# A four-part transformer kernel: an expert choice made earlier, a split of h made one part earlier, and a rotation moved to one engine

## The diff under test

- Six batches' experts are chosen ahead of the copy of the logits in retention's last iteration on VectorE, instead of seven behind it; the chooser in the gelu part takes two batches instead of one.
- The two parts of h share one buffer, `c.h_parts`, in the gelu part and in attention. The head of attention's batch 0 is rounded on ScalarE behind its last gelu, and the rest is taken on VectorE ahead of the last accumulation. The gated rows of batch 7 are written to that batch's place in `c.hT_store`, and their add to x stands in attention's first iteration.
- GpSimd's `times_cos` is gone. VectorE multiplies with cosines and sines in one instruction, into two products. The features of q and k are put in order by halves on the host (even ones first in each head), with their weights, biases and tables, so a turned pair lies 8 elements apart; the add is two instructions, one for each half.

```diff
-        chooser = Chooser(c, ctx, "gate", range(B - 1))
+        chooser = Chooser(c, ctx, "gate", range(B - 2))
...
                         if x_left:
                             moments_x(b + 2)
+                    if final:
+                        chooser.coefficients(dve)
                     if not first:
                         keep_logits(b - 1)
...
                 iteration(B - 1, final=True)
-                chooser.coefficients(dve)
                 moments_2(B - 1, (2, 3))
                 update_x(B - 1)
...
-        chooser = Chooser(c, ctx, "e0_gate", range(B - 1, B))
+        chooser = Chooser(c, ctx, "e0_gate", range(B - 2, B))
-        h_parts, coef = sb("h_parts", [P, 2, KC, S], F32R), sb("coef", [P, NT, E])
+        h_parts, coef = c.h_parts, sb("coef", [P, NT, E])
...
                 iteration(B - 1, final=True)
+                act.wait_ge(next_done, 1)
+                act.wait_ge(up_done, E * B)
+                nc.scalar.activation(h_parts[:, HEAD], c.hT[:, :, 0, :], ACT.Identity).then_inc(head_done, 1)
...
+                def rest_of_coming_h():
+                    dve.wait_ge(head_done, B + 1)
+                    nc.vector.tensor_tensor(h_parts[:, REST], c.hT[:, :, 0, :], h_parts[:, HEAD].bitcast(F32),
+                                            ALU.subtract).then_inc(h_split, 1)
...
+                        if e == E - 1 and final:
+                            rest_of_coming_h()
                         accumulate(b, e)
...
-                    gate_rows(b)
+                    gate_rows(b, rows_by_token(c, B - 1) if final else y[:])
...
                 iteration(B - 1, final=True)
-                update_x(B - 1)
...
-        qk, turned, rotated = (c.early[:, n].rearrange("p (u n) -> p u n", u=2) for n in range(3))
+        qk = c.early[:, 0].rearrange("p (u n) -> p u n", u=2)
+        products = c.early[:, 1:3].rearrange("p u (c n) -> p u c n", c=2)
...
-                def times_cos(b, t):
-                    if t >= 2 or not is_first(b):
-                        pool.wait_ge(rot_done, NT * b + t - 1)
-                    pool.wait_ge(qk_scaled, NT * b + t + 1)
-                    nc.gpsimd.tensor_tensor(heads_of(rotated[:, t % 2, :]), heads_of(qk[:, t % 2, :]),
-                                            cos[:, t, :].unsqueeze(1).broadcast_to([P, 2 * H, HD]),
-                                            ALU.mult).then_inc(cos_done, 1)
...
-                        if t == 0:
-                            pe.wait_ge(h_split, b + 1)
+                        if t == 0 and b:
+                            pe.wait_ge(h_split, b)
...
                     dve.wait_ge(qk_scaled, NT * b + t + 1)
-                    src = qk[:, buf, :].rearrange("p (h d two) -> p h d two", two=2, d=HD // 2)
-                    to = turned[:, buf, :].rearrange("p (h d two) -> p h d two", two=2, d=HD // 2)
-                    sines = sin[:, t, :].rearrange("p (d two) -> p d two", two=2)
-                    for i in range(2):
-                        last = nc.vector.tensor_tensor(to[:, :, :, i], src[:, :, :, 1 - i],
-                                                       sines[:, :, i].unsqueeze(1).broadcast_to([P, 2 * H, HD // 2]),
-                                                       ALU.mult)
-                    last.then_inc(sin_done, 1)
+                    nc.vector.tensor_tensor(products[:, buf].rearrange("p c (h d) -> p c h d", d=HD),
+                                            heads_of(qk[:, buf, :]).unsqueeze(1).broadcast_to([P, 2, 2 * H, HD]),
+                                            cos_sin[:, t].unsqueeze(2).broadcast_to([P, 2, 2 * H, HD]),
+                                            ALU.mult).then_inc(multiplied, 1)
...
-                    cosines, sines = (heads_of(v[:, buf, :]).unsqueeze(2).broadcast_to([P, 2 * H, 2, HD])
-                                      for v in (rotated, turned))
-                    nc.vector.tensor_tensor(twice(b, t).rearrange("p (h u d) -> p h u d", u=2, d=HD), cosines, sines,
-                                            ALU.add).then_inc(rot_done, 1)
+                    cosines, sines = (products[:, buf, n].rearrange("p (h i d) -> p h i d", i=2, d=HD // 2) for n in range(2))
+                    to = twice(b, t).rearrange("p (h u i d) -> p h u i d", u=2, i=2, d=HD // 2)
+                    for i in range(2):
+                        last = nc.vector.tensor_tensor(
+                            to[:, :, :, i], cosines[:, :, i].unsqueeze(2).broadcast_to([P, 2 * H, 2, HD // 2]),
+                            sines[:, :, 1 - i].unsqueeze(2).broadcast_to([P, 2 * H, 2, HD // 2]), ALU.add)
+                    last.then_inc(rot_done, 1)
...
                         update_x(p)
+                    else:
+                        nc.vector.tensor_tensor(c.x[:, B - 1], c.x[:, B - 1], rows_by_token(c, B - 1), ALU.add
+                                                ).then_inc(last_x_done, 1)
                     keep_quad(b, 1)
...
-                rest_of_h(0)
                 dve.wait_ge(tables_loaded, N_TABLES)
```

More of the change, by code:

```diff
@@ L1416, in attention_part @@
         norm, norm_last = Norm(c, ctx, "at_norm", eps[:]), Norm(c, ctx, "at_norm_last", eps[:])
-        (last_rows_done, last_turned, last_h_done, last_squares_done, last_kept) = (
-            c.sem("at_" + n) for n in "last_rows_done last_turned last_h_done last_squares_done last_kept".split())
-        h_parts = sb("h_parts", [P, 2, KC, S], F32R)
-        qk, turned, rotated = (c.early[:, n].rearrange("p (u n) -> p u n", u=2) for n in range(3))
+        (last_x_done, last_rows_done, last_turned, last_h_done, last_squares_done, last_kept) = (
+            c.sem("at_" + n) for n in "last_x_done last_rows_done last_turned last_h_done last_squares_done last_kept".split())
+        h_parts = c.h_parts
+        qk = c.early[:, 0].rearrange("p (u n) -> p u n", u=2)
+        products = c.early[:, 1:3].rearrange("p u (c n) -> p u c n", c=2)
         wide = sb("wide", [P, 2, QUAD * S])
@@ L1594, in _ @@
                 place_values(0, 0, early=True)
-                for t in range(NT):
-                    times_cos(0, t)
                 iteration(0, 0, False, True, early=True)
@@ L1696, in output_by_feature @@
                         pe.wait_ge(qk_scaled, NT * (b + 2) + 2)
-                    transposes(nc.tensor, c, a_ps, rows_by_token(b)).then_inc(oT_done, 1)
+                    transposes(nc.tensor, c, a_ps, rows_by_token(c, b)).then_inc(oT_done, 1)
                 def project(b, *ts):
@@ L1713, in next_by_feature @@
                     pe.wait_ge(xn_done, b + 1)
-                    transposes(nc.tensor, c, a_ps, rows_by_token(b)).then_inc(xT_done, 1)
+                    transposes(nc.tensor, c, a_ps, rows_by_token(c, b)).then_inc(xT_done, 1)
                 def route(b, bank):
@@ L1727, in last_by_feature @@
                     pe.wait_ge(last_rows_done, 1)
-                    transposes(nc.tensor, c, a_ps, rows_by_token(B - 1)).then_inc(last_turned, 1)
+                    transposes(nc.tensor, c, a_ps, rows_by_token(c, B - 1)).then_inc(last_turned, 1)
                 def sum_last_squares():
@@ L1827, in head_of_h @@
                 def head_of_h(b):
-                    if not is_first(b):
-                        act.wait_ge(c.start, 1)
-                        act.wait_ge(qk_done, NT * b)
+                    act.wait_ge(c.start, 1)
+                    act.wait_ge(qk_done, NT * b)
                     nc.scalar.activation(h_parts[:, HEAD], c.hT[:, :, b, :], ACT.Copy).then_inc(head_done, 1)
@@ L2007, in update_x @@
                     dve.wait_ge(x_biased, b + 1)
-                    nc.vector.tensor_tensor(c.x[:, b], c.x[:, b], rows_by_token(b), ALU.add).then_inc(x_done, 1)
+                    nc.vector.tensor_tensor(c.x[:, b], c.x[:, b], rows_by_token(c, b), ALU.add).then_inc(x_done, 1)
                 def moments(b):
@@ L2866, in rope_tables @@
     sign = np.where(np.arange(HD) % 2 == 0, -1.0, 1.0)
-    return tuple(np.ascontiguousarray(v.astype(np.float32).reshape(NT, P, HD).transpose(1, 0, 2))
-                 for v in (np.cos(emb), np.sin(emb) * sign))
+    cos, sin = (v.astype(np.float32).reshape(NT, P, HD // 2, 2).transpose(1, 0, 3, 2) for v in (np.cos(emb), np.sin(emb) * sign))
+    both = np.stack([cos, sin[:, :, ::-1]], axis=2)
+    return np.ascontiguousarray(both.reshape(P, NT, 2, HD))
 def kernel(**inputs):
```

59 lines of the change are left out of this document (27 added, 32 removed).

## The computation

```python
# layer 0: retention, then eight gelu experts, two of them chosen per token
sig = sigmoid(h @ W_ret + b_ret); ret = 0.5*sig + 0.5*ret_before     # a scan over tokens
h1 = layernorm(h + ret); out = layernorm(h1 + gelu(h1 @ W1 + b1) @ W2 + b2)
gates = softmax(h @ gate_w); top2 = top_k(gates, 2)                   # the choice of experts
y_e = gelu(h @ w1[e] + b1[e]) @ w2[e] + b2[e]                         # weighted with the two gates
# layer 1: attention with a rotation, then a shared and eight routed silu experts
q, k = rms_norm(h) @ q_w.T + q_b, rms_norm(h) @ k_w.T + k_b           # 16 heads of 16
x1, x2 = x[..., ::2], x[..., 1::2]                                    # the rotation of q and k
x_rot = stack([-x2, x1], axis=-1).reshape(x.shape)
q = q * cos + x_rot * sin
weights = sigmoid(q @ k.T / 4); weights /= sum(weights); attn = (weights @ v) @ o_w.T + o_b
```

## Baseline

| | |
|---|---|
| median of 3 runs | 1590.48 us (1588.34 to 1591.08) |
| profiled execution | 1593.44 us, its span 1591.7 us |
| TensorE busy | 1456.8 us (92%) |
| VectorE busy | 1135.3 us (71%) |
| ScalarE busy | 932.2 us (59%) |
| GpSimd busy | 412.3 us (26%) |
| mean granted clock of TensorE | 0.963 |

### One profiled run, no edit

How to read it: one execution, slowest core, us unless ns; L and a number is a source line. 1 busy time by engine, 2 the same in 40 slices (tenths; PEclk the granted TensorE clock), 3 DMA queues, 4 the chain that set the end, 5 groups by cost and what they waited for, 6 DMA issues and landing times. The chain is left out here.

```text
span 1591.7 us, 29222 instructions
## 1 busy us (share of the span) xinstructions
PE 1456.8 (92%) x10406; PEld 1167.0 (73%) x10406; DVE 1135.3 (71%) x2334; ACT 932.2 (59%) x1174; POOL 412.3 (26%) x414
## 2 busy tenths in 40 slices
PE   6899999868999986899999999878999999999998
PEld 4688888757888874454455545447889999999987
DVE  4667777658878876646876786545667877878768
ACT  2466666424555543757766776744347777777752
POOL 1132232330100012221243243323213333333320
PEclk9899999969999996989999999989999999999999
DMA  8000000210000000040000000102338888888864
GB/s 278 1 1 0 0 0 0 80 42 1 0 0 0 0 4 24 14 149 2 1 22 19 19 29 14 66 19 70 124 121 232 232 236 231 236 232 232 237 154 158
DMA packets 65871, 130.52 MB, mean 82 GB/s; under 512 B 8665, under 2 KB 39170, under 8 KB 65282
## 3 DMA queue, kind: packets, MB, share of 16 engines
q1 hardware_dynamic: 51490, 110.39, 22.4%
q0 software_dynamic: 14304, 19.15, 5.8%
HBM read 97.51 MB, written 32.00 MB: 81 GB/s over the span
## 5 line engine op out<-in xcount | busy, mean ns | idle before, releaser
L1837 ACT ACTIVATE at_wide<-at_sc_ps 128x2048 f32<-128x2048 f32 x128 | 240.5, 1879 | 105.2 <-PE at_sc_ps L1662 102.3
L52 PE MATMUL e_gate_ps<-e_h_parts,e_w 128*128 128x256 f32 (+1 forms) x1128 | 178.4, 306 | 9.0 <-DVE e_w L2555 5.9
L2296 POOL DMA_INDIRECT sums<-e_y,e_row_ids x78 | 121.6, 1559 | 247.4 <-ACT e_y L2501 229.4
L2555 DVE TENSOR_TENSOR e_w<-early,e_w 128x1024 fp32r<-128x1024 f32 x123 | 147.1, 1223 | 42.6 <-ACT e_w L2437 42.6
L52 PE MATMUL e_up_ps<-e_h_parts,e_w 128*128 128x256 f32 (+1 forms) x1128 | 176.2, 304 | 0.0
L52 PEld LDWEIGHTS e_gate_ps<-e_h_parts,e_w 128*128 128x128 f32 x1128 | 156.0, 194 | 17.1 <-DVE e_w L2555 6.1
L52 PEld LDWEIGHTS e_up_ps<-e_h_parts,e_w 128*128 128x128 f32 x1128 | 156.1, 194 | 8.2
L1676 PE MATMUL at_o_ps<-at_wide,at_v_ones 128*32 128x512 f32 x1024 | 138.2, 612 | 0.2 <-issue 0.2
L2392 PE MATMUL e_down_ps<-e_w,e_hidden 128*128 128x256 f32 x936 | 128.0, 286 | 1.0 <-DVE e_hidden L2604 1.0
L2437 ACT ACTIVATE e_w<-early 128x1024 fp32r<-128x1024 f32 x123 | 125.1, 1048 | 2.4 <-DMA early<-in_experts 2.4
L1662 PE MATMUL at_sc_ps<-at_qT,at_kT 32*128 32x512 f32 x1024 | 95.9, 449 | 29.9 <-ACT at_wide L1837 28.0
(11 more groups left out here) (354 smaller groups left out, 2718.2 us busy)
## 6 DMA issues: line engine op xcount, KB each, us to landing
early<-in_experts SPq DMA_DIRECT2D x123, 512.0 KB, 4.7
e_rows_in<-slots SPq DMA_DIRECT2D x39, 272.0 KB, 3.4
sums<-shared SPq DMA_DIRECT2D x17, 256.0 KB, 3.3
x<-in_L_attn_x SPq DMA_DIRECT2D x8, 512.0 KB, 9.7
gate<-gates SPq DMA_DIRECT2D x4, 1024.0 KB, 4.7
slots<-shared SPq DMA_DIRECT2D x15, 272.0 KB, 3.3
out<-x SPq DMA_DIRECT2D x7, 512.0 KB, 3.5
e_sums<-sums SPq DMA_DIRECT2D x4, 512.0 KB, 4.8
```

The lines of the kernel that those rows point to most:

```text
L52: last = pe.matmul(out, left(i), right(j), start=n == 0, stop=n == len(steps) - 1)
L1837: nc.scalar.activation(wide[:, u % 2, :], sc_ps[:].rearrange("p n s -> p (n s)"), ACT.Sigmoid, scale=float(HD) ** -0.5).then_inc(sig_done, 1)
L2296: pool.indirect_dma_start(c.sums_dram[:, :], bass.IndirectOffsetOnAxis(ap=row_ids[:, j % 2, t:t + 1], axis=0), y[:, j % 2, t, :], None, co ...
L2555: nc.vector.tensor_tensor(w[:, buf, REST, q], raw[:, q], w[:, buf, HEAD, q].bitcast(F32), ALU.subtract).then_inc(w_split, 1)
```

## Measured

The edit saved 0.96% of the run time.

The changed kernel takes 1577.43 us, the median of 4 runs (1575.14 to 1577.57), beside 1590.78 for the kernel before (4 runs): a ratio of 0.9904, with a 95% interval of 0.9892 to 0.9916. Timed once more with the experiments it came to 0.9908 (0.9894 to 0.9921). That is 13.4 us less by the two medians, whose quotient is 0.9916, and up to 15.3 us by the ratios. The forecast was 1574.0, 16.6 less, with a range of 1567 to 1583.

A forecast was written before the change was run, and what follows sets the result against it. TensorE was taken as the bound inside attention, with VectorE holding it up at three places. The terms -5.2 + 1.1 - 3.4 - 2.1 - 7.0 = -16.6 us gave 1576.8 profiled, 1574 us as median, range 1567 to 1583.

The forecast's parts named there:

- The choice moved up: End of retention: choosing six batches earlier lets the last statistics start at 329.7 instead of 334.94, -5.2 us.
- The later choice: End of the gelu part's first iteration: choosing two batches there takes 1.1 us more, all on the path, +1.1 us.
- The first h split ahead: Between gelu experts and attention: TensorE starts attention at 594.4 instead of 597.84, -3.4 us.
- Rotation ahead of the iterations: Batch 0's four token tiles at attention's start, a stretch bound by VectorE: shorter rotation, -2.1 us.
- Rotation in the iterations: Seven attention iterations preparing a next batch: q and k come 1.1 us earlier in each, -7.0 us.
- The 2.7 us of "issue": TensorE waits inside attention, ahead of transposes, counted with the q and k waits among 8.3 us the rotation can remove.
- The lock bit: Attention: GpSimd's add to x slips between the half adds; 2 us, 1576, within the forecast; at worst 14 us, 1588, chance 0.04.
- Short runs: Rotation: short runs of elements, not GpSimd, slow VectorE's instructions; +22 us, 1613; chance 0.04.
- The clock did not stay up: Attention's start: rival that the shorter pause keeps TensorE at 2.4 GHz, 3 us more gained, 1571; chance 0.08.
- No other wait took the place: Attention iterations: rival that sigmoid waits replace the 7.0 gain, -9.6, 1581; chance 0.14 together with early choice held up.
- the 3 us that would have shown it: Attention: sign of a wrong forecast, TensorE's waits for the sigmoids growing by more than 3 us.
- From the profile to the median: Whole kernel: last step, taking the median of runs as 2.96 us below the profiled execution, 1576.8 to 1574 us.

The follow-up runs named there:

- Experiment 6: Changed kernel with the gelu part's choice for two batches cut into four pieces at places where VectorE waits; 1570.29 us, ratio to before 0.9873.
- 1: Kernel before with only the choice of experts split into six and two batches and moved up; ratio to before 0.9979.
- 4: Kernel before with only the h parts of the gelu part and attention in one buffer allocated ahead, no instruction changed; ratio to before 1.0003.
- experiment 9: Kernel before without GpSimd's products with the cosines, VectorE's two sine products left as they were; 1584.86 us.
- 8: Kernel before with 1728 unused bytes a partition allocated ahead of the gelu part's h parts; run once for its profile, no time to compare.
- 3: Kernel before with only both rotation products on VectorE and their tables; ratio to before 0.9955.
- 7: Changed kernel with the second choice's buffers allocated behind hidden instead of ahead of it, no instruction changed; ratio to before 0.9906.
- experiment 10: Changed kernel with GpSimd again multiplying by the cosines for batches 0 and 1, into a buffer nobody reads; 1580.33 us, ratio to before 0.9938.

## Afterwards

### Why the prediction was right, step by step

The reasons held, and the sum of 16.6 was 1.3 to 3.2 us too large. That it came out so near is in part luck: the largest term was too large by 4 us, and gains that no term names make up for part of it.

- *The choice moved up, -5.2.* The pause behind retention's last product went from 11.79 to 6.54 us, -5.25, in every kernel with the early choice. The first profile showed only 3.4 of it because of the slow narrow tile (2.05 us), which is not the change's.
- *The later choice, +1.1.* 3.91 - 2.84 = 1.07, and its work takes 5.55 us (5.6 forecast). Not in the sum, since it was there before: the half clock behind the pause. Experiment 6 took both away and got 5 us.
- *The first h split ahead, -3.4.* The pause fell by 3.68. The subtraction (588.48 to 589.70) lies beside TensorE's last product, which ends at 589.51; the moved update of x ran at 645.19 for 1.21 us, with 1.75 us of idle time left behind it.
- *Rotation ahead of the iterations, -2.1.* 27.12 to 24.93 in the second profile, -2.2, with first products of nearly the same length (4.62 and 4.31); between the split alone and the changed kernel, both with first products of 5.46 us, 27.95 to 26.04, -1.9.
- *Rotation in the iterations, -7.0.* This is the term that was mis-sized, in two ways that cancel in part. The starts of the output transposes, of the next layer's transposes and of the next output transposes, in the kernel before and in the changed kernel profiled again:

```profile
865.46 1.09 PE L241 MATMUL at_a_ps<-ident,hT 128*128 128x128 f32 x8
897.62 1.06 PE L241 MATMUL at_a_ps<-ident,hT 128*128 128x128 f32 x8 [0.32 <-issue]
919.67 1.09 PE L241 MATMUL at_a_ps<-ident,hT 128*128 128x128 f32 x8
...
847.61 1.09 PE L241 MATMUL at_a_ps<-ident,hT 128*128 128x128 f32 x8
878.61 1.06 PE L241 MATMUL at_a_ps<-ident,hT 128*128 128x128 f32 x8 [0.17 <-issue]
902.20 1.09 PE L241 MATMUL at_a_ps<-ident,hT 128*128 128x128 f32 x8
```

  From the start of the output transposes to that of the next layer's transposes in the same iteration, before needs 32.04, 32.07, 32.87, 32.16, 32.12 and 33.17 us, the changed kernel profiled again 31.02, 31.01, 31.45, 31.00, 30.99 and 31.82: -7.1, and the first iteration, up to there, another -1.0. These stretches gave 8.1, not 7.0; the waits listed above, with "issue", fell by 5.5 us of it. But from the next layer's transposes to the next output transposes four iterations grew, from 22.05, 22.05, 22.04 and 18.34 to 23.58, 23.59, 23.60 and 18.84 us, with the clock at 0.83 in three of them as shown: 5.1 us given back, so that 3.0 of the 7.0 are left. That the stage still shows -7.1 is owed to the second iteration of before, whose clock fell to 0.74 between 680 and 700 us (26.21 us where the changed kernel and the split alone need 22.40). This fall is not one execution's alone: of six profiles without the split ahead five have it (before, 1, 4 and 9 with 26.2 to 26.8 us, 8 with 23.3; not 3), of eight with it one (7, with 26.9). Whether the change takes it away is not shown.
- *The 2.7 us of "issue".* I took them for the last parts of q and k arriving late. They stayed at 2.3, and at 2.0 in experiment 9, whose rotation is shorter still. So they did not come from it. Around one of them, VectorE in the changed kernel:

```profile
720.70 1.37 DVE L232 TENSOR_SCALAR hT<-x,at_norm_moments,at_norm_inv_std 128x256 f32<-128x256 f32 x4
722.04 0.75 DVE L1945 SCALAR_TENSOR_TENSOR at_qT<-at_a_ps,at_sign,at_qT 128x512 fp32r<-128x512 f32 x1
722.70 0.74 DVE L1952 SCALAR_TENSOR_TENSOR at_kT<-at_a_ps,at_odd,at_kT 128x512 fp32r<-128x512 f32 x1
```

  TensorE's transposes start at 723.55, behind the last of these. What stands right ahead of the last parts is the normalising, and ScalarE's roundings of q and k, which end at 722.01 and 722.49. One of these sets the time; which one no run tried.
- *The rivals.* The lock bit in four iterations, but first in another place: a pair of half adds (2.25 us at 797.90) met GpSimd's product of gate and bias (798.64 to 799.60), which stands just ahead of its add to x, and the next tile's pair (1.52 us at 802.03) met that add. TensorE waited nowhere for the rest of the output heads. Short runs are not slow: 674 to 687 ns an add, and 443 in experiment 9. (In that rival's sum a pair of slow adds is 2.1 us more than the 1.28 taken, not 2.2, and the turning point is adds of 1.1 us, not 1.2.) The clock did not stay up at attention's start (0.50 in the first profile, 0.67 in the second). No other wait took the place: the waits for the sigmoids, 14.1 us against 12.4 and 27.7 against 28.0 over all iterations, did not grow by the 3 us that would have shown it.
- *From the profile to the median.* I took the profiled execution's 2.96 us over the median as a constant to subtract. It is none: the changed kernel's profiled execution took 0.14 us more than its median, and the second one 4.7 less than that of its runs. The sum gives 1576.8 for a profiled execution, and that took 1577.57; most of the 3.4 us by which the median was missed lies in this step. The near hit in the profile owes 3.8 us to the fall in the second iteration of before.
- *The terms as measured.* -5.25 and +1.07 for the choices, -3.68 for the split, -2.0 and -8.1 for the rotation, +5.1 for the clock and +0.4 for the place of the buffers make -12.5 us, where the times show 13.4 to 15.3. The rest, 1 to 3 us, no run assigns; the second iteration's fall and the products ahead of the silu part are where the profiles differ.

### What to carry to other kernels

Price a part of a change from the pause it shortens and from its instructions, and check these in the trace: here they repeated to 0.1 us, while stretches of products moved by 2 us between two executions of the same kernel. A wait that is removed may be paid back in clock, as in seven of eight profiles here; so compare the length of whole iterations, not the list of waits. A block of small VectorE instructions in front of a double-buffered chain cost its overhang and then the clock behind it here: cutting it into the idle places of the chain gave 5 us.

### What the runs showed of the hardware

TensorE's granted clock fell in stretches where it was busy 10.00 of 10 us (0.50, that is 1.2 of 2.4 GHz, from 841.70 to 844.00 in the changed kernel). The last pause ahead of that one, 1.14 us for the sigmoids, had ended at 832.64; the kernel before has the same pause at the same place, and its clock stayed at 1.00. The clock stayed up in three such stretches when 1 us of waiting was put back at the end of the iteration before, but also in one profile without that wait (experiment 10). Moving buffers by 1728 bytes a partition changed a group of 12 products from 1.53 or 1.54 to 1.58 us without any change of instructions. A pair of half adds of 1.28 us on VectorE took 2.35 us beside a product on GpSimd, and GpSimd's product 2.27 us instead of 1.45.
